# A vision transformer layer: the raw FFN copies move into tT, seven tiles of exponentials, the last t transposes behind gelu 7

## The chip, the cores and the metric

The kernel runs on the 8 NeuronCores of one Trainium2 chip. Each core computes one of eight batch rows; all have the same weights, and nothing passes between them. The time is that of the slowest core in device microseconds. Three runs of the kernel before gave 149.14, 150.56 and 150.68 us, so the median is 150.56 us. The profiled execution is another one, of 150.77 us.

## The reference

```python
h = einsum('bhid,oi,od->bho', x, weighted_sum, weight)        # 8 x 512 x 256, from 1024 inputs a token
h = concatenate([cls_tok, h], axis=1)                         # 513 tokens
h = h + attn(layernorm(h))                                    # 16 heads of 16, causal, softmax, then WO
z = layernorm(h)
logits = z @ router_w + router_b                              # 8 experts, the best 2 are kept
mw = softmax(logits) * mask_of_top2
t = einsum('bsh,ehr->bser', z, w1) * mw[..., None]            # 8 experts x 64
mixed = einsum('bser,erf->bsf', t, w2)                        # 512 -> 1024
out = gelu(mixed) @ lin2_w + lin2_b                           # 1024 -> 256
h = h + out
```

## The kernel before, in words

A core holds its 512 tokens as four tiles of 128, in two halves p = 0 and p = 1 of two tiles each; the class token (CLS) goes with half 0. Where more than bf16 is needed, a matrix is split in a high and a low part, and a product becomes three matmuls (`three`, L408): ACT copies the high part, DVE (or POOL) subtracts it from the original for the low part.

The work is a list of steps. `STREAMS` has some twenty streams of steps with a letter each, and the string `WEAVE` picks from them letter by letter. Every engine walks through this one list and issues its own share of each step, in order; semaphores connect the engines. So the string is the order on every engine. A capital B is a step `exp(1,g,kt)`: PE makes scores of four heads in one of two double banks of PSUM (the ring `scores`), ACT takes their exponentials into one of `PT_SLOTS` tiles `pt` (L961), POOL clears what lies above the diagonal. A letter b is a step of `values(1) + onward(1)`: products with v (`pv`, L599), which free a tile, the sums and divisions, and behind them for half 1 `att`, `wo`, `z2`, `zt2`, `router`, `logits`, two `w1` and two `tt`. A letter f is a step of the FFN.

`tt(p, t)` brings t (one tile of 128 tokens by 512) into columns: PE transposes it in four pieces (L415) into one of two banks (the ring `general`), ACT copies `tT_hi` (L873), DVE subtracts for `tT_lo` (L1051). `tT_hi` and `tT_lo` have a part for each half. `mid(p, f)` is one of eight slices of the FFN's inner 1024 columns: 12 matmuls (L408) that read all tiles of `tT` of that half. In half 0, DVE copies the result out of PSUM (`raw`, L1268), and a step of its own, `gelu(f)`, takes the gelu from there on ACT (L1010), copies `g_hi` (L1012) and lets DVE subtract `g_lo` (L1275). `raw` lies apart for all eight slices, 8 x 258 numbers per partition. In half 1 the gelu reads PSUM. `g`, `g_hi` and `g_lo` have three slots; `gelu(f)` waits until `lin(0, f-3)` has read its slot. `lin(p, f)` is the second matrix of the FFN, 6 matmuls.

The largest distance of an exponential from the products whose tile it takes is set by this line in ACT's `exp_unit`, and the tile by the other:

```python
_, p0, g0, kt0 = last = last_values(EXPS[u - PT_SLOTS])
A.activation(pt[:, u % PT_SLOTS, :, 0:n], ps[:, :, 0:n], ACT.Exp, scale=DK ** -0.5).then_inc(free, 1)
```

Of the kernel before, what the change touches and what calls it, by code (L numbers as in the profile page):

```python
# [13 lines left out]
ACT = mybir.ActivationFunctionType  # L14
AX_X = mybir.AxisListType.X
F32 = mybir.dt.float32
# [4 lines left out]
P = 128  # L21
B, S, IN, DD = 8, 512, 256, 4
D, NH, DK = 256, 16, 16
NE, RK, F = 8, 64, 1024
NT = S // P
KX = IN * DD // P
HT = D // P
NC = NE * RK // P
NF = F // P
HALF = S // 2  # L30
CLS = NT
WIDE = HALF + 2
# [3 lines left out]
HH = NH // 2  # L36
# [10 lines left out]
BLOCKS = {Q_HIGH: (0, 1), Q_LOW: (2,), K_HIGH: (0, 2), K_LOW: (1,)}  # L47
QK_ORDER = (0, 2, 1, 3)
SLOTS = NH // 2
PT_SLOTS = 5  # L50
G_SLOTS = 3
LIN_LAG = 2

# [6 lines left out]
def max_units(qt, hh):  # L60
    w = max(1, 512 // (P * (qt + 1)))
    return [("max", qt, s, w) for s in range(PAIRS * hh, PAIRS * (hh + 1), w)]
# [65 lines left out]
gggwxwogxx rgxowKrxkr worrrxxkxk krrhouKkkk lukzKKKzhl uKKzzKljzj jzhljuujjc  # L128
qhcqjjlmhm hcmqqmvsmm mAvmAlmAam amsmchlmcm acAAmhamaa aAmAsamamA ahcaamaBaa
aaBamaBamc ammhaBBmbb BbbmbabsaB BbaBBabbaB BabblBBblb baaBBbbabb bbbbblabbf  # L130
bbbMbMfbMb MMfbfMbffM bfMffbffbf bfbfffffff ffffffffff ffffff
"""


# [14 lines left out]
def last_values(unit):  # L149

    return ("pv",) + unit[1:4]
# [58 lines left out]
def build(nc, xT, cls_tok, wrow, wsT, wqk, wv, wo, rw, rb, w1, w2, lw, lb, out):  # L210
    ctx = ExitStack()
    with ctx:
        def sb(name, shape, dt=F32):
            return ctx.enter_context(nc.sbuf_tensor(name, shape, dt))

        def sem(name):
            return ctx.enter_context(nc.semaphore(name))

        def overlay(*layouts):

            tensors = []
            for layout in layouts:
                with ExitStack() as own:
                    keep = ctx if layout is layouts[-1] else own
                    tensors += [keep.enter_context(nc.sbuf_tensor(name, shape, dt)) for name, shape, dt in layout]
            return tensors
# [16 lines left out]
        _, x_raw, _, w2_raw, _, lw_raw, x_hi, x_lo, wtok_hi, wtok_lo, w2_hi, w2_lo, lw_hi, lw_lo = overlay(  # L243
            [("over_x_hi", [P, KX, S], F32), ("x_raw", [P, KX, S], F32)],
            [("over_w2_hi", [P, NC, F], F32), ("w2_raw", [P, NC, F], F32), ("over_lw_hi", [P, NF, D], F32), ("lw_raw", [P, NF, D], F32)],
            [("x_hi", [P, KX, S], F32R), ("x_lo", [P, KX, S], F32R), ("wtok_hi", [P, KX, D], F32R), ("wtok_lo", [P, KX, D], F32R)],
            [("w2_hi", [P, NC, F], F32R), ("w2_lo", [P, NC, F], F32R), ("lw_hi", [P, NF, D], F32R), ("lw_lo", [P, NF, D], F32R)])

        tm, tT_hi, tT_lo, aT, cmp1, cmp2, wqk_in, wqk_hi, wqk_lo, wv_in, wv_hi, wv_lo, zT_hi, zT_lo = overlay(
            [("tm", [P, 3, NE * RK], F32), ("tT_hi", [P, 2, NC, WIDE], F32R), ("tT_lo", [P, 2, NC, WIDE], F32R),  # L250
             ("aT", [P, HT, HALF], F32), ("cmp1", [P, 3, NE, NE], BF16), ("cmp2", [P, 3, NE, NE], BF16)],
            [("wqk_in", [P, HT, 2 * D], F32), ("wqk_hi", [P, HT, 2 * D], F32R), ("wqk_lo", [P, HT, 2 * D], F32R),
# [2 lines left out]

        parts, w_row, pt = overlay([("parts", [P, 2, 4, S], F32R), ("w_row", [P, DD, D], F32)], [("pt", [P, PT_SLOTS, 2, 512], F32)])

        warm = sb("warm", [P, P], BF16)
        ws_sb, ones_row, at = overlay([("ws_sb", [P, HT, D], F32), ("ones_row", [P, P], F32)], [("at", [P, NT, D], F32)])

        outT, mT = overlay([("outT", [P, HT, WIDE], F32)], [("mT", [2 * HH, 2, 2, HALF], F32)])

        w1_in, wtok, g, g_hi, g_lo = overlay(
            [("w1_in", [P, HT, NE * RK], F32), ("wtok", [P, 2, HT, D], F32)],
            [("g", [P, G_SLOTS, WIDE], F32), ("g_hi", [P, G_SLOTS, WIDE], F32R), ("g_lo", [P, G_SLOTS, WIDE], F32R)])


        raw = sb("raw", [P, NF, WIDE])
        hn = sb("hn", [P, NT + 1, D])
        z = sb("z", [P, NT + 1, D])  # L270
        stats, mv = sb("stats", [P, NT + 1, 6]), sb("mv", [P, NT + 1, 2])
# [14 lines left out]
            [("z2T_hi", [P, HT, HALF + P], F32R), ("z2T_lo", [P, HT, HALF + P], F32R), ("ot", [P, 2, HALF], F32)])  # L286
        twice = sb("twice", [P, ROWS])
        minus_ones = sb("minus_ones", [P, 1])
        lg, lgT = sb("lg", [P, 2, 3, NE]), sb("lgT", [2 * NE, HALF + P])
        lmax, lsum = sb("lmax", [P, 3]), sb("lsum", [P, 3])  # L290
        rank, mw = sb("rank", [P, 3, NE]), sb("mw", [P, 3, NE])

# [1 line left out]
        def ring(name, banks):  # L294
            return Ring(banks, [sem(f"{name}_full{i}") for i in range(len(banks))], [sem(f"{name}_free{i}") for i in range(len(banks))])

        scores, general, weighted = ring("scores", double), ring("general", bank[0:2]), ring("weighted", bank[2:4])
# [19 lines left out]
        shift_in = [[sem(f"shift_in{p}{hh}") for hh in range(2)] for p in range(2)]  # L317
# [4 lines left out]
        g_ready, g_hi_ready, g_lo_ready, g_used = sem("g_ready"), sem("g_hi_ready"), sem("g_lo_ready"), sem("g_used")  # L322
# [56 lines left out]
        def half_tiles(p):  # L379
            return (2 * p, 2 * p + 1)  # L380

        def routed(p):

            return HALF + P if p == 0 else HALF

        def columns(p):
            return WIDE if p == 0 else HALF

        def mid_ring(p, f):
            return general if p == 0 or f % 2 else mids  # L390

        def g_slot(p, f):
            return (NF * p + f) % G_SLOTS
# [8 lines left out]
        def _(pe):  # L402
# [181 lines left out]
            def pv(p, g, kt):  # L584
# [10 lines left out]
                n, last = HALF - q0, kt == 2 * p + 1  # L595
                slot = EXPS.index(unit) % PT_SLOTS
                for j in range(4):
# [164 lines left out]
        def _(pool):  # L762
# [74 lines left out]
            def exp_unit(p, g, kt):  # L837
                unit = ("exp", p, g, kt)
                if unit in DIAG:

                    n = HALF * (p + 1) - max(HALF * p, kt * P)
                    scores.taken(pool, unit)
                    tiles = pt[:, EXPS.index(unit) % PT_SLOTS, :, 0:2 * n].rearrange("p e (i q) -> p e i q", i=2)[:, :, :, 0:P]
                    G.affine_select(out=tiles, in_=tiles, compare_op=ALU.is_ge, fill=0.0, base=0,  # L844
# [18 lines left out]
        def _(act):  # L863
            A = nc.scalar
# [5 lines left out]
            def part_high(name, dst, src):  # L870

                general.written(act, name)
                A.activation(dst, src(general.at(name)[0]), ACT.Copy).then_inc(split_hi, 1)  # L873
# [75 lines left out]
            def exp_unit(p, g, kt):  # L949
                unit = ("exp", p, g, kt)  # L950
                u = EXPS.index(unit)
                if u >= PT_SLOTS:

                    _, p0, g0, kt0 = last = last_values(EXPS[u - PT_SLOTS])
                    if kt0 == 2 * p0 + 1:
# [4 lines left out]
                n = 2 * (HALF * (p + 1) - max(HALF * p, kt * P))  # L960
                A.activation(pt[:, u % PT_SLOTS, :, 0:n], ps[:, :, 0:n], ACT.Exp, scale=DK ** -0.5).then_inc(free, 1)  # L961

# [16 lines left out]
            def router(p):  # L979
                ps, free = general.written(act, ("router", p))  # L980
                if p == 0:
                    act.wait_ge(small_in, 4 * 16)
                else:
                    general.taken(act, ("logits", 0))
                A.activation(lgT[:, 0:routed(p)], ps[0:2 * NE, 0:routed(p)], ACT.Identity, bias=rb_sb[:, 0:1]).then_inc(free, 1)
# [5 lines left out]

            def tt(p, t):
                i, n = (2, 2) if t == CLS else (t % 2, P)
                part_high(("tt", p, t), tT_hi[:, p, :, P * i:P * i + n], lambda ps: ps[:, 0:NC * n].rearrange("p (c t) -> p c t", c=NC))

            def slot_free(p, f):
# [9 lines left out]
            def gelu(f):  # L1006
                slot = g_slot(0, f)
                slot_free(0, f)
                general.taken(act, ("mid", 0, f))
                A.activation(g[:, slot, :], raw[:, f, :], ACT.Gelu).then_inc(g_ready, 1)  # L1010
                act.wait_ge(g_ready, f + 1)
                A.activation(g_hi[:, slot, :], g[:, slot, :], ACT.Copy).then_inc(g_hi_ready, 1)  # L1012

# [26 lines left out]
        def _(dve):  # L1040
            V = nc.vector
# [5 lines left out]
            def rest_of(name, dst, src, hi):  # L1047

                dve.wait_ge(split_hi, SPLITS.index(name) + 1)
                ps, free = general.written(dve, name)  # L1050
                V.tensor_tensor(dst, src(ps), hi.bitcast(F32), ALU.subtract).then_inc(free, 1)  # L1051
# [125 lines left out]

            def shift(p, hh):

                for qt in half_tiles(p):  # L1180
                    for u in max_units(qt, hh)[-2:]:
                        scores.taken(dve, u)
                tiles, heads = slice(2 * p, 2 * p + 2), slice(HH * hh, HH * (hh + 1))
                m, c = top[:, tiles, heads], cs[:, tiles, heads]
                hi, lo = mhl[:, tiles, hh, :, 0, :], mhl[:, tiles, hh, :, 1, :]
                step(V.tensor_tensor(m, m, c, ALU.max))
                step(V.tensor_copy(hi, by_parity(m)))
                V.tensor_tensor(lo, by_parity(m), hi.bitcast(F32), ALU.subtract).then_inc(mhl_ready, 1)
                V.tensor_tensor(csd[:, tiles, heads], c, m, ALU.subtract).then_inc(csd_ready, 1)
# [70 lines left out]
            def tt(p, t):  # L1260
                i, n = (2, 2) if t == CLS else (t % 2, P)
                cols = slice(P * i, P * i + n)
                rest_of(("tt", p, t), tT_lo[:, p, :, cols], lambda ps: ps[:, 0:NC * n].rearrange("p (c t) -> p c t", c=NC), tT_hi[:, p, :, cols])

            def mid(p, f):
                if p == 0:
                    ps, free = general.written(dve, ("mid", 0, f))
                    V.tensor_copy(raw[:, f, :], ps[:, 0:WIDE]).then_inc(free, 1)  # L1268
                    return
                rest_g(p, f)  # L1270

# [48 lines left out]
```

## Time and profile before

| what | value |
|---|---|
| median of three runs | 150.56 us |
| the profiled execution, its own time | 150.77 us |
| its span on the slowest core (core 3) | 149.0 us |
| spans of the eight cores | 145.5 to 149.0 us |
| PE busy | 136.1 us, 91% |
| DVE busy | 91.7 us, 61% |
| ACT busy | 76.9 us, 52% |
| POOL busy | 42.5 us, 29% |
| chain of waits | PE 71%, DVE 15%, DMA 5%, ACT 2% |

The time is 1.8 us longer than the span of its slowest core. Busy shares are averages over stages with different limits: the loads and token projection up to about 21 us, attention from there, and the FFN from about 102 us. The chain of waits is followed back from the last instruction; an engine's share in it is the part of the span in which it was the one that others waited for.

### The profile page before, as it was taken

The page shows a single profiled execution, that of the slowest core. Times are in us where ns is not written, and L with a number is a line of the kernel's source. Part 1 is how long each engine was busy: PE and PEld are TensorE (multiplying, and loading weights), DVE is VectorE, ACT ScalarE, POOL GpSimd, SP SyncE. Part 2 cuts the span into 40 slices and gives each one's busy share as a digit, 9 for nine tenths or more (in the row PEclk, how much of TensorE's full clock was granted, in tenths as well). Part 3 has the DMA queues.
Part 4 walks back from the last instruction along what each step waited for, and adds up shares of the span by engine and source line. Part 5 has one row for each costly group of instructions (what it writes and reads, how often), then busy time and mean ns, then how long its engine had stood idle before and what let it go on. Part 6 is the DMA issues. An engine that isn't in the chain of part 4 may idle for free.

```text
span 149.0 us, 2806 instructions; the slowest of 8 cores (145.5 to 149.0 us)
## 1 busy us (share of the span) xinstructions
PE 136.1 (91%) x1061; PEld 105.8 (71%) x1061; DVE 91.7 (61%) x210; ACT 76.9 (52%) x143; POOL 42.5 (29%) x61
## 2 busy tenths in 40 slices
PE   6879998878979799999998989999999999999992
PEld 2579997756637474545565547668898989999991
DVE  4597967755684927989899536556386547311220
ACT  2676434647735145576874686571804435453342
POOL 6500321003090129745111331994010250000000
PEclk9999999996899969999999999999999999999999
DMA  4899400997000000000000000000000000020002
GB/s 84 223 302 333 153 4 2 319 281 244 4 0 0 7 0 4 7 0 4 0 4 0 4 4 0 0 4 2 0 0 4 0 0 0 4 71 0 0 2 70
DMA packets 4767, 7.99 MB, mean 54 GB/s; under 512 B 721, under 2 KB 2961, under 8 KB 4754
## 3 DMA queue, kind: packets, MB, share of 16 engines
q1 hardware_dynamic: 4752, 7.81, 17.1%
q8 instruction: 8, 0.13, 0.4%
q14 instruction: 5, 0.04, 0.1%
q10 hardware_dynamic: 2, 0.00, 0.0%
HBM read 7.22 MB, written 0.53 MB: 52 GB/s over the span
## 4 chain that ended last, share of the span: by engine, by line
PE 71%; DVE 15%; DMA 5%; ACT 2%; issue 2%; SPq 1%; POOL 0%; ACTq 0%; DVEq 0%
PE bank L408 35%; PE double L408 10%; DVE top L1176 10%; PE bank L599 5%; PE bank L415 5%; PE double L580 5%; DMA x_raw<-in_x 4%; PE double L561 3%; PE double L481 3%; PE bank L532 2%; PE double L557 2%; DVE ks L1140 2%; DMA qs<-mT 1%; ACT pt L961 1%; DVE raw L1268 1%
## 5 line engine op out<-in xcount | busy, mean ns | idle before, releaser
L1176 DVE TENSOR_REDUCE top<-double 128x2 f32<-128x768 f32 (+3 forms) x22 | 24.1, 1123 | 6.3 <-PE double L561 6.2
L961 ACT ACTIVATE pt<-double 128x1024 f32<-128x1024 f32 (+1 forms) x24 | 20.5, 881 | 13.6 <-PE double L580 13.3
L1275 DVE TENSOR_TENSOR g_lo<-g,g_hi 128x258 fp32r<-128x258 f32 (+1 forms) x16 | 6.8, 424 | 16.4 <-ACT g_hi L1022 14.0
L844 POOL TENSOR_SCALAR_AFFINE_SELECT pt<-pt 128x512 f32<-128x512 f32 x16 | 10.2, 647 | 18.8 <-ACT pt L961 18.8
L408 PE MATMUL bank<-tT_hi,w_hi 128*128 128x258 f32 (+1 forms) x48 | 14.1, 294 | 0.2
L776 POOL TENSOR_TENSOR rstd<-veps,minus_half 128x2 f32<-128x2 f32 (+1 forms) x6 | 4.8, 804 | 31.2 <-DVE veps L1061 31.2
L408 PE MATMUL bank<-tT_lo,w_hi 128*128 128x258 f32 (+1 forms) x48 | 13.5, 282 | 0.0
L408 PE MATMUL bank<-tT_hi,w_lo 128*128 128x258 f32 (+1 forms) x48 | 13.5, 281 | 0.0
L408 PE MATMUL bank<-wtok_hi,x_hi 128*128 128x256 f32 x32 | 10.6, 331 | 1.3 <-DVE x_lo L1102 1.3
L599 PE MATMUL bank<-pt,va 128*32 128x256 f32 (+1 forms) x192 | 11.6, 351 | 0.0
L580 PE MATMUL double<-qs,ks 64*128 64x256 f32 (+1 forms) x96 | 10.2, 312 | 1.3 <-DVE top L1176 0.8
L580 PEld LDWEIGHTS double<-qs,ks 64*128 64x128 f32 x96 | 7.0, 190 | 5.6 <-issue 2.8
L561 PE MATMUL double<-ks,qs 64*128 64x128 f32 (+3 forms) x64 | 10.9, 388 | 0.0
L408 PE MATMUL bank<-wtok_lo,x_hi 128*128 128x256 f32 x32 | 10.2, 320 | 0.0
L408 PE MATMUL bank<-wtok_hi,x_lo 128*128 128x256 f32 x32 | 10.2, 318 | 0.0
L796 POOL TENSOR_TENSOR w_lo<-w_raw,w_hi 128x512 fp32r<-128x512 f32 x8 | 10.1, 1281 | 0.3 <-ACT w_hi L878 0.3
L408 PEld LDWEIGHTS bank<-tT_hi,w_hi 128*128 128x128 f32 x48 | 9.0, 188 | 0.7 <-DVE raw L1268 0.6
L408 PEld LDWEIGHTS bank<-tT_lo,w_hi 128*128 128x128 f32 x48 | 9.1, 189 | 0.0
L408 PEld LDWEIGHTS bank<-tT_hi,w_lo 128*128 128x128 f32 x48 | 9.1, 189 | 0.0
L408 PEld LDWEIGHTS bank<-wtok_hi,x_hi 128*128 128x128 f32 x32 | 7.4, 231 | 2.0 <-issue 2.0
L557 PE MATMUL double<-maskq,identb 128*128 128x128 bf16 (+2 forms) x44 | 7.3, 247 | 1.6 <-DVE top L1176 0.7
L481 PE MATMUL double<-parts,pick 64*128 64x512 f32 x32 | 5.7, 461 | 2.4 <-DVE ks L1140 1.1
(193 smaller groups left out, 351.3 us busy)
## 6 DMA issues: line engine op xcount, KB each, us to landing
w_raw<-in_w SPq DMA_DIRECT2D x1, 2048.0 KB, 10.9
x_raw<-in_x SPq DMA_DIRECT2D x3, 512.0 KB, 9.7
lw_raw<-in_lw SPq DMA_DIRECT2D x1, 1024.0 KB, 13.4
x_raw<-in_x SPq DMA_DIRECT2D x2, 256.0 KB, 5.6
wqk_in<-in_wqk SPq DMA_DIRECT2D x1, 512.0 KB, 10.9
w_in<-in_w SPq DMA_DIRECT2D x1, 512.0 KB, 11.6
out_h<-outT SPq DMA_DIRECT2D x2, 129.0 KB, 2.0
ws_sb<-in_ws SPq DMA_DIRECT2D x1, 256.0 KB, 3.3
```

The lines of the kernel that those rows point to most:

```text
L408: ins = T.matmul(ps, lhs(a), rhs(b), start=first and i == 0, stop=last and i == len(products) - 1, skip_group_check=True)
L415: ins = T.transpose(dst(ps), src, ident[0:n, 0:n])
L481: ins = T.matmul(ps[:, u, :], pick[rows_of(u), which, b, :], parts[rows_of(u), part, tile, :], start=(part == 0), stop=(part == 1))
L557: T.matmul(ps[:, e, 0:w * n].rearrange("p (h n) -> p h n", h=w)[:, :, n - P:n], identb[:, :], maskq[:, :].rearrange("p (a n) -> p a n", a= ...
L561: ins = T.matmul(ps[:, e, i * n:(i + 1) * n], qs[rows_of(e), s0 + i, qt * P:(qt + 1) * P], ks[rows_of(e), s0 + i, 0:n], start=False, stop= ...
L580: ins = T.matmul(ps[:, e, i * n:(i + 1) * n], ks[rows_of(e), 2 * g + i, kt * P:(kt + 1) * P], qs[rows_of(e), 2 * g + i, q0:q0 + n], start= ...
L599: ins = T.matmul(ps[32 * j:32 * j + 32, q0:HALF], va[:, kt, 4 * g + j, :], pt[:, slot, e, i * n:(i + 1) * n], start=(kt == 0), stop=last, ...
L796: G.tensor_tensor(cut(rest), cut(loaded), cut(high).bitcast(F32), ALU.subtract).then_inc(w_part if part == 0 else w_split, 1)
L844: G.affine_select(out=tiles, in_=tiles, compare_op=ALU.is_ge, fill=0.0, base=0, pattern=[[0, 2], [0, 2], [1, P]], channel_multiplier=-1).t ...
L961: A.activation(pt[:, u % PT_SLOTS, :, 0:n], ps[:, :, 0:n], ACT.Exp, scale=DK ** -0.5).then_inc(free, 1)
L1176: V.tensor_reduce(dst, ps[:, :, 0:w * n].rearrange("p e (s n) -> p e s n", s=w), AX_X, ALU.max).then_inc(free, 1)
L1275: V.tensor_tensor(g_lo[:, slot, 0:n], g[:, slot, 0:n], g_hi[:, slot, 0:n].bitcast(F32), ALU.subtract).then_inc(g_lo_ready, 1)
```

## The change

Three things change, and they hang together through the memory.

- `raw` loses its own place. Its slices 0 to 3 go into the part of `tT_hi` that belongs to half 1, slices 4 to 7 into that of `tT_lo`. These parts are written by `tt(1, t)`. So ACT and DVE now wait in `tt(1, t)` until gelu 7 has read its slice (`g_ready`), and the string puts both `tt` of half 1 behind `gelu(7)`.
- `PT_SLOTS` becomes 7. Which exponentials and products follow each other does not change.
- `lgT` (the router's logits) shares its place with `mT` and `outT`; ACT waits in `router(0)` for the DMAs that read `mT`. DVE waits in `shift` for its own reduction of `cst`.

```diff
-PT_SLOTS = 5
+PT_SLOTS = 7
...
-bbbMbMfbMb MMfbfMbffM bfMffbffbf bfbfffffff ffffffffff ffffff
+bbbMbMfbMb MMfbfMbffM bfMffbffbf ffbbffffff ffffffffff ffffff
...
-        tm, tT_hi, tT_lo, aT, cmp1, cmp2, wqk_in, wqk_hi, wqk_lo, wv_in, wv_hi, wv_lo, zT_hi, zT_lo = overlay(
+        _, _, raw_a, _, raw_b, tm, tT_hi, tT_lo, aT, cmp1, cmp2, wqk_in, wqk_hi, wqk_lo, wv_in, wv_hi, wv_lo, zT_hi, zT_lo = overlay(
+            [("over_tm", [P, 3, NE * RK], F32), ("over_tT_hi", [P, NC, WIDE], F32), ("raw_a", [P, NC, WIDE], F32), ("over_tT_lo", [P, NC, WIDE], F32), ("raw_b", [P, NC, WIDE], F32)],
...
-        outT, mT = overlay([("outT", [P, HT, WIDE], F32)], [("mT", [2 * HH, 2, 2, HALF], F32)])
+        lgT, outT, mT = overlay([("lgT", [2 * NE, HALF + P], F32), ("outT", [P, HT, WIDE], F32)], [("mT", [2 * HH, 2, 2, HALF], F32)])
...
-        raw = sb("raw", [P, NF, WIDE])
...
+        def raw(f):
+
+            return (raw_a if f < NC else raw_b)[:, f % NC, :]
...
                 if p == 0:
                     act.wait_ge(small_in, 4 * 16)
+                    for hh in range(2):
+                        act.wait_ge(shift_in[0][hh], 32)
...
             def tt(p, t):
                 i, n = (2, 2) if t == CLS else (t % 2, P)
+                if p == 1:
+                    act.wait_ge(g_ready, NF)
...
-                A.activation(g[:, slot, :], raw[:, f, :], ACT.Gelu).then_inc(g_ready, 1)
+                A.activation(g[:, slot, :], raw(f), ACT.Gelu).then_inc(g_ready, 1)
...
             def shift(p, hh):
 
+                general.taken(dve, ("cst", p))
...
                 cols = slice(P * i, P * i + n)
+                if p == 1:
+                    dve.wait_ge(g_ready, NF)
...
-                    V.tensor_copy(raw[:, f, :], ps[:, 0:WIDE]).then_inc(free, 1)
+                    V.tensor_copy(raw(f), ps[:, 0:WIDE]).then_inc(free, 1)
```

The order on PE ahead of the first FFN slice of half 1, before. The matmuls of `tm` are the transposes of `tt(1,2)` and `tt(1,3)`, those of `g` are `lin(0,4)` and, from the third last row on, `lin(0,5)`:

```order
L415 MATMUL bank<-ident,tm 128x128 [waits general_free1]
L415 MATMUL bank<-ident,tm 128x128 x3
L408 MATMUL double<-g_hi,lw_hi 128x258 [waits g_lo_ready]
L408 MATMUL double<-g_lo,lw_hi 128x258
L408 MATMUL double<-g_hi,lw_lo 128x258
L408 MATMUL double<-g_hi,lw_hi 128x258
L408 MATMUL double<-g_lo,lw_hi 128x258
L408 MATMUL double<-g_hi,lw_lo 128x258
L415 MATMUL bank<-ident,tm 128x128 [waits general_free0]
L415 MATMUL bank<-ident,tm 128x128 x3
L408 MATMUL double<-g_hi,lw_hi 128x258 [waits g_lo_ready]
```

And in the changed kernel:

```order
L412 MATMUL double<-g_hi,lw_hi 128x258 [waits g_lo_ready]
L412 MATMUL double<-g_lo,lw_hi 128x258
L412 MATMUL double<-g_hi,lw_lo 128x258
L412 MATMUL double<-g_hi,lw_hi 128x258
L412 MATMUL double<-g_lo,lw_hi 128x258
L412 MATMUL double<-g_hi,lw_lo 128x258
L419 MATMUL bank<-ident,tm 128x128 [waits general_free1]
L419 MATMUL bank<-ident,tm 128x128 x3
L419 MATMUL bank<-ident,tm 128x128 [waits general_free0]
L419 MATMUL bank<-ident,tm 128x128 x3
L412 MATMUL double<-g_hi,lw_hi 128x258 [waits g_lo_ready]
```

`lin(0,4)` now comes first, and the two transposes follow each other; the number of matmuls is the same.

The order on ACT at the same place, before; `g<-raw` are gelu 6 and gelu 7, `g<-double` is the first gelu of half 1:

```order
L1010 ACTIVATE g<-raw 128x258 [waits general_free0,g_used]
L1012 ACTIVATE g_hi<-g 128x258 [waits g_ready]
L873 ACTIVATE tT_hi<-bank 128x4x128 [waits general_full1]
L873 ACTIVATE tT_hi<-bank 128x4x128 [waits general_full0]
L1010 ACTIVATE g<-raw 128x258 [waits general_free0,g_used]
L1012 ACTIVATE g_hi<-g 128x258 [waits g_ready]
L1020 ACTIVATE g<-double 128x256 [waits mids_full0,g_used]
```

And in the changed kernel:

```order
L1018 ACTIVATE g<-raw_b 128x258 [waits general_free0,g_used]
L1020 ACTIVATE g_hi<-g 128x258 [waits g_ready]
L1018 ACTIVATE g<-raw_b 128x258 [waits general_free0,g_used]
L1020 ACTIVATE g_hi<-g 128x258 [waits g_ready]
L877 ACTIVATE tT_hi<-bank 128x4x128 [waits general_full1,g_ready]
L877 ACTIVATE tT_hi<-bank 128x4x128 [waits general_full0,g_ready]
L1028 ACTIVATE g<-double 128x256 [waits mids_full0,g_used]
```

The two copies of `tT_hi` changed places with gelu 7 and its `g_hi`, and each has a wait more. On DVE the two `tT_lo` stand behind the `g_lo` of gelu 7 in the same way:

```order
L1286 TENSOR_TENSOR g_lo<-g,g_hi 128x258 [waits g_hi_ready] x2
L1059 TENSOR_TENSOR tT_lo<-bank,tT_hi 128x4x128 [waits general_full1,split_hi,g_ready]
L1059 TENSOR_TENSOR tT_lo<-bank,tT_hi 128x4x128 [waits general_full0,split_hi,g_ready]
L1286 TENSOR_TENSOR g_lo<-g,g_hi 128x256 [waits g_hi_ready] x8
```

Before, one `g_lo` stood ahead of them and one behind, ahead of the eight of half 1. The exponentials keep their places on ACT; their second wait now names products that stand two tiles further back, and two of them lose it.

## Rows read from the trace of the kernel before

**Rows 1.** Cores: span and mean granted TensorE clock of a core.

```profile
core 3: 149.0 us, clock 0.977
core 4: 145.5 us, clock 1.000
```

**Rows 2.** Chain that ended last, in order of time: start us, us, what.

```profile
66.42 0.05 DVEq L195
...
127.26 0.08 issue
127.34 2.38 PE double L408 x18
```

**Rows 3.** Stretches, core 3: length, busy of PE, PEld, DVE, ACT, POOL, PEclk, DMA.

```profile
32.00:34.00 2.00, 1.38 (x10) 0.88 (x10) 1.28 (x2) 0.82 (x1) 0.00 (x0) 1.00 0.96 307
...
36.00:38.00 2.00, 2.00 (x11) 2.00 (x11) 0.44 (x2) 1.13 (x2) 0.50 (x1) 0.50 0.10 31
...
52.00:54.00 2.00, 2.00 (x11) 1.86 (x9) 0.61 (x4) 0.55 (x1) 0.67 (x1) 0.50 0.00 0
...
127.00:146.00 19.00, 18.90 (x157) 18.43 (x155) 4.04 (x10) 7.59 (x20) 0.00 (x0) 1.00 0.05 15
```

**Rows 4.** Waits: who waited for whom, us in total, times, longest us.

```profile
ACT pt L961 <- PE double L580: 13.3, 12, 3.1
...
PEld double L557 <- ACT pt L961: 1.6, 3, 0.7
```

**Rows 5.** Timeline of ACT: start us, us, instruction, times [idle before <-releaser].

```profile
93.74 1.94 ACT L961 ACTIVATE pt<-double 128x1024 f32<-128x1024 f32 x2 [0.62 <-PE double L580]
...
97.44 1.51 ACT L961 ACTIVATE pt<-double 128x1024 f32<-128x1024 f32 x2
```

**Rows 6.** Timeline of PE: products with v of the last two groups.

```profile
93.80 1.07 PE L599 MATMUL bank<-pt,va 128*32 128x256 f32 x16
...
97.44 0.86 PE L599 MATMUL bank<-pt,va 128*32 128x256 f32 x16
```

**Rows 7.** Timeline of PE: end of lin(0,3), transposes, lin(0,5), end of lin(0,6).

```profile
122.38 0.28 PE L408 MATMUL double<-g_hi,lw_lo 128*128 128x258 f32 x1
...
124.08 0.60 PE L415 MATMUL bank<-ident,tm 128*128 128x128 f32 x4
...
125.23 0.60 PE L415 MATMUL bank<-ident,tm 128*128 128x128 f32 x4
125.59 0.36 PE L408 MATMUL double<-g_hi,lw_hi 128*128 128x258 f32 x1
...
126.98 0.28 PE L408 MATMUL double<-g_hi,lw_lo 128*128 128x258 f32 x1
```

**Rows 8.** Timeline of DVE: tT_lo and its next, tm of tile 3, second tT_lo.

```profile
99.56 0.69 DVE L1051 TENSOR_TENSOR tT_lo<-bank,tT_hi 128x512 fp32r<-128x512 f32 x1 [1.29 <-ACT tT_hi L873]
100.17 0.29 DVE L1199 TENSOR_TENSOR num<-bank,ocls 128x136 f32<-128x136 f32 x1
...
124.35 0.69 DVE L1257 TENSOR_TENSOR tm<-bank,mw 128x512 f32<-128x512 f32 x1 [0.56 <-PE bank L408]
...
126.51 0.69 DVE L1051 TENSOR_TENSOR tT_lo<-bank,tT_hi 128x512 fp32r<-128x512 f32 x1 [0.46 <-ACT tT_hi L873]
```

**Rows 9.** Timeline of ACT: gelus 0 and 1, gelu 6, second tT_hi, gelu 7.

```profile
106.56 0.42 ACT L1010 ACTIVATE g<-raw 128x258 f32<-128x258 f32 x1
107.01 0.42 ACT L1012 ACTIVATE g_hi<-g 128x258 fp32r<-128x258 f32 x1
107.34 0.40 ACT L1010 ACTIVATE g<-raw 128x258 f32<-128x258 f32 x1
...
122.70 0.42 ACT L1010 ACTIVATE g<-raw 128x258 f32<-128x258 f32 x1 [1.24 <-PE double L408]
...
125.87 0.60 ACT L873 ACTIVATE tT_hi<-bank 128x512 fp32r<-128x512 f32 x1 [0.55 <-PE bank L415]
126.37 0.41 ACT L1010 ACTIVATE g<-raw 128x258 f32<-128x258 f32 x1
```

More of the change, by code:

```diff
@@ L288, in build @@
         minus_ones = sb("minus_ones", [P, 1])
-        lg, lgT = sb("lg", [P, 2, 3, NE]), sb("lgT", [2 * NE, HALF + P])
+        lg = sb("lg", [P, 2, 3, NE])
         lmax, lsum = sb("lmax", [P, 3]), sb("lsum", [P, 3])
```

## The prediction

> **What bounds the kernel now.** I read the cores first, then the chain of waits, then the stretches, and only then the two places that the change touches. The slowest core took 149.0 us with a mean granted clock of 0.977, and the quickest 145.5 us at 1.000 [rows 1], so some 3.5 us of the span depend on the clock of the core that happens to be last. The chain of waits runs mostly through PE. After 127 us nothing but PE is in it: its last piece of waiting, 0.08 us at 127.26, stands just ahead of the first matmuls of `mid(1,0)` at 127.34 us [rows 2]. From 127 to 146 us PE is busy for 18.90 of 19 us at clock 1.00 [rows 3]. So whatever delays `mid(1,0)` delays the end by as much, and whatever happens on ACT or DVE before it costs nothing unless PE is made to wait.
>
> **Seven tiles of exponentials.** A tile less would make ACT's exponentials wait for the products with v; two tiles more can only give back a wait that is there. The table of waits puts all idle time of ACT before an exponential, 13.3 us in 12 waits, to PE's score matmuls (L580), none to the products that free a tile (L599) [rows 4]. The written order says why: of the 19 exponentials from the sixth on, 17 stand behind the products that free their tile on PE already, and PE works in order, so their scores are the later event. The two others are `exp(1,3,1)` and `exp(1,3,3)`, each second in a pair. The first pair runs on ACT from 93.74 to 95.68 us; the two are alike, so the second begins near the middle, 94.7 [rows 5]. The products it needs are the first four of sixteen that start at 93.80 and end at 94.87 [rows 6], so a quarter of the time, with the length of a matmul added, has them done by about 94.4. In the second pair the products start at 97.44 and end at 98.30 [rows 6], and their first four are done near 98.0; the second exponential, which is the shorter one, begins past the middle of 97.44 to 98.95, after 98.2 [rows 5]. Neither wait is the last to end. I take **0** for this part. Its bounds are 0 and what PE loses to exponentials that are late: 1.6 us, from three waits of its weight loads [rows 4].
>
> The written order makes no use of the two tiles either: the order of exponentials and products is the same string as before.
>
> **Raw copies in the second half of tT.** The eight copies out of PSUM (L1268) and the eight gelus that read them keep their shapes and their places on DVE and ACT; only addresses differ. Cost 0, and no reason for a gain. What it does cost is the new rule that `tT` for half one may not be written until gelu 7 has read its raw values, and the new order that follows.
>
> **The transposes behind gelu 7.** Before, PE did `tt(1,2)` at 124.08, `lin(0,4)`, `tt(1,3)` at 125.23, `lin(0,5)` from 125.59 and `lin(0,6)` up to the last matmul at 126.98 [rows 7], and `mid(1,0)` at 127.34 [rows 2]. That start hung on DVE: the second `tT_lo` began at 126.51 and took 0.69 us [rows 8], and `mid(1,0)` began 0.83 us after that start. PE itself was free from about 127.10, 0.12 us behind the start of its last matmul, so 0.24 us were lost.
>
> Now worked out in the new order, from the first event that can't move, the end of `w1(1,3)` ahead of 124.08:
> - `lin(0,4)` takes the place at 124.08. Its six matmuls are as those of `lin(0,5)` in spacing, 0.12 us; the last starts near 124.68 and ends 0.28 us later, 124.96.
> - gelu 7 needs the slot that `lin(0,4)` frees. For gelu 6 the same step was 122.38 + 0.28 = 122.66 on PE [rows 7] to 122.70 on ACT [rows 9]: 0.04 us. So gelu 7 starts at **125.00** instead of 126.37.
> - From a gelu's start to that of its `g_hi` copy is 0.45 us (106.56 to 107.01), from there to ACT's next start 0.33 us (107.01 to 107.34) [rows 9]. The first `tT_hi` starts at 125.78. PE's part of it is ready: `tt(1,2)` follows `lin(0,4)` at 124.80 and takes 0.36 us, as from 125.23 to 125.59 [rows 7].
> - From one `tT_hi` to the next start on ACT is 0.50 us (125.87 to 126.37) [rows 9], so the second starts at 126.28 and, at 0.60 us, ends at 126.88. Its transposes follow `tm` for tile 3, which ends at 124.35 + 0.69 = 125.04 [rows 8], so they are through by 125.6 or so.
> - DVE starts `tT_lo` 0.04 us after `tT_hi` ends (125.87 + 0.60 = 126.47 to 126.51 [rows 8, 9]): the first at 126.42. The next can start 0.61 us later, as from 99.56 to 100.17 [rows 8]: **127.03**. This is later than 126.88 + 0.04, so it is DVE that ends last. `g_lo` of gelu 7 lies ahead of both, between 125.9 and 126.3, and delays neither.
> - `mid(1,0)` starts 0.83 us behind, at **127.86** instead of 127.34: **+0.52 us**.
>
> Meanwhile PE has `tt(1,3)` until about 125.55 and then 1.51 us of `lin(0,5)` and `lin(0,6)` (125.59 to 126.98 + 0.12 [rows 7]), so it is free at about 127.05 and stands still for 0.8 us where it stood 0.24. Put differently: the two `lin` behind the transposes are the cover, as before, but the copies that they have to cover now begin behind gelu 7 and its `g_hi`, and come back to back. The lower bound is 0 (the copies come in time for PE as before); the upper is 0.52 plus 0.05 us for each of four added waits, 0.72. A wait that gets a semaphore instruction of its own cost DVE 0.05 us at 66.42 [rows 2]; here most of them can pass while ACT or DVE is still waiting, so I add 0.05 and take **+0.57**.
>
> **Waits added elsewhere.** `shift` gets one more wait, for DVE's own earlier reduction, met long before. Four times 0.05 us [rows 2], of which the one at 66.42 lies on the chain: **+0.05**, between 0 and 0.2. The router's copy on ACT waits for DMAs that landed long before: 0 to 0.1 us on ACT beside other work of PE, taken as 0. Behind it there queue only exponentials, which wait for PE.
>
> **Sum.** 0 + 0 + 0.57 + 0.05 = +0.62 us. On the profiled execution's 150.77 us (149.0 us span and 1.8 us around it) this makes 151.4. That execution lies 0.2 us above the median of the three runs shown, 150.56, so I say **151.2 us**, 0.4% slower. What can be told from no change here is about 1%.
>
> **Rivals.**
> 1. *The tiles were the limit, and the exponentials run ahead.* What PE loses to late exponentials is the 1.6 us that its weight loads wait for one [rows 4]; if two tiles more give all of it back, the result is 151.2 - 1.6 = 149.6 us. For it speaks only that these gaps repeat; against it that ACT's release is PE's own scores each time [rows 4]. Chance 0.06. The Trainium skill, Perfetto Trace Analysis, Optimization Strategy, says that the same gap repeating on the engine that should be saturated can mean that buffers for the next tile are too few; by that rule this rival would be the likely case.
> 2. *The tail is covered.* If ACT and DVE go through the copies some 0.5 us quicker than I string them, `mid(1,0)` starts as before and the result is 150.6 us. Against it: each step above is a start-to-start distance of this trace. Chance 0.12.
> 3. *The clock falls in the last stage*, the case on the slower side. PE would stand still for 0.8 us near 127 us, then run alone on the path. After the gaps of the earlier stage (PE busy for 1.38 of 2 us from 32 to 34) this core ran at 0.50 from 36 to 38 us, and again from 52 to 54 [rows 3], that is at 1.2 instead of 2.4 GHz. Core 3 lost 3.5 us to core 4 [rows 1] with these two drops, 1.75 us each: 151.2 + 1.75 = 152.9 us. It decides if the one gap is enough to bring a drop; against it that PE is nearly full behind it (18.90 of 19 us [rows 3]) and, with `lin` and `w1` without a pause, ahead of it, while the earlier stage had gap after gap. Chance 0.10. The Trainium skill, Perfetto Trace Analysis, Matmul Optimizations, asks for matmuls back to back, because the engine scales its power by utilization; by that sentence a new gap is a risk in itself.
>
> The forecast has the remaining 0.72.
>
> **Numbers.** Forecast and rival 2 lie within 1%, save for a few in a hundred where the measurement or the clock of the last core carries the forecast beyond it. Faster by over 1%: 0.06 + 0.01 = 0.07. Slower by over 1%: 0.10 + 0.03 = 0.13. Within 1%: 0.80. The range reaches from rival 1 at 149.6, which is also what the lowest run of 149.14 becomes with 0.5 us more, to 152.0: the highest run, 150.68, with the upper bounds of 0.72 and 0.2, and 0.4 for a core that loses a little more to its clock. Rival 3 is left out above.
>
> **What would show it.** ACT: gelu 7 ahead of both `tT_hi`, some 1.4 us earlier; the copies 0.4 to 1.1 us later. DVE: the two `tT_lo` back to back, the second near 127.0 on a core like this. PE: a wait of some 0.8 us for DVE ahead of `mid(1,0)`, and nothing changed before 124 us. Waits of exponentials: again PE's L580, near 13 us. I am wrong if PE's idle time ahead of `mid(1,0)` stays at 0.2 us, if the exponentials' waits shrink by a microsecond, or if the clock is below 1.00 after 127 us.

## The result: 1.8% slower, in a part that the prediction had priced at nothing

The changed kernel took 153.26 us (median of four runs, 152.42 to 153.78) against 150.62 us for the kernel before; the ratio is 1.0176, with a 95% interval of 1.0112 to 1.0239. The forecast was 151.2 us, 0.4% slower, with a range up to 152.0 us. Ratios, here and below, compare only executions in the quicker of the two states that the chip shows, so they can differ a little from the ratio of two medians.

The cores of the changed kernel's profiled execution, with span and mean granted clock, answer to [rows 1]:

```profile
core 0: 149.6 us, clock 0.966
core 1: 145.5 us, clock 0.997
core 2: 149.5 us, clock 0.977
core 3: 146.6 us, clock 0.997
core 4: 149.8 us, clock 0.977
core 5: 147.1 us, clock 0.997
core 6: 148.1 us, clock 0.974
core 7: 149.8 us, clock 0.966
```

Cores 1, 3 and 5, which kept their clock, took 145.5 to 147.1 us; the five that lost it took 148.1 to 149.8. So two questions stand apart: what a core loses at full clock, and why more of them lose the clock.

**At full clock.** The first event that both kernels have in common after the loads, DVE's first `ks`, serves as zero. From there to DVE's last `g_lo` core 4 of the kernel before took 109.47 us, and cores 1, 3 and 5 of the changed one 110.32 to 110.39: 0.9 us more. They come in two places. One is the tail. The timelines of ACT, DVE and PE on core 1 of the changed kernel (start us, us, instruction, times, idle before and what ended it) answer to [rows 2], [rows 8] and [rows 9]:

```profile
120.93 0.42 ACT L1018 ACTIVATE g<-raw_b 128x258 f32<-128x258 f32 x1 [1.41 <-PE double L412]
121.38 0.42 ACT L1020 ACTIVATE g_hi<-g 128x258 fp32r<-128x258 f32 x1
121.71 1.07 ACT L877 ACTIVATE tT_hi<-bank 128x512 fp32r<-128x512 f32 x2
...
120.29 0.69 DVE L1266 TENSOR_TENSOR tm<-bank,mw 128x512 f32<-128x512 f32 x1 [0.55 <-PE bank L412]
...
122.38 1.29 DVE L1059 TENSOR_TENSOR tT_lo<-bank,tT_hi 128x512 fp32r<-128x512 f32 x2
...
123.81 0.36 PE L412 MATMUL double<-tT_hi,w_hi 128*128 128x256 f32 x1 [0.61 <-DVE tT_lo L1059]
```

From `tm` of tile 3 to `mid(1,0)` it is 123.81 - 120.29 = 3.52 us; before it was 127.34 - 124.35 = 2.99 [rows 2, 8]. The 0.53 us are the tail that was forecast. The other 0.4 us lie 60 us earlier, in a stage that should not have changed.

**The early place.** Four lines of core 4 of the kernel before, one engine after the other. They show the third `shift`: DVE's subtract for `mhl` (L1188) and its subtract for `csd` (L1189), POOL's select on the tile of `exp(0,2,1)` (L844), and PE's transposes that wait for `mhl` (L415).

```profile
63.25 0.17 DVE L1188 TENSOR_TENSOR mhl<-top,mhl 128x16 fp32r<-128x16 f32 x1
63.35 0.61 DVE L1189 TENSOR_TENSOR csd<-cs,top 128x16 f32<-128x16 f32 x1
...
63.29 0.65 POOL L844 TENSOR_SCALAR_AFFINE_SELECT pt<-pt 128x512 f32<-128x512 f32 x1 [1.46 <-ACT pt L961]
...
63.48 0.39 PE L415 MATMUL bank<-ident,mhl 128*16 128x128 f32 x2 [0.23 <-DVE mhl L1188]
```

The same on core 1 of the changed kernel, with the division (L1214) and the select on the next tile behind it:

```profile
62.47 0.64 DVE L1197 TENSOR_TENSOR mhl<-top,mhl 128x16 fp32r<-128x16 f32 x1
63.03 0.16 DVE L1198 TENSOR_TENSOR csd<-cs,top 128x16 f32<-128x16 f32 x1
...
63.68 0.70 DVE L1214 TENSOR_TENSOR at<-num,rden 128x128 f32<-128x128 f32 x1
...
62.45 0.64 POOL L848 TENSOR_SCALAR_AFFINE_SELECT pt<-pt 128x512 f32<-128x512 f32 x1 [1.41 <-ACT pt L965]
63.60 0.64 POOL L848 TENSOR_SCALAR_AFFINE_SELECT pt<-pt 128x512 f32<-128x512 f32 x1 [0.52 <-ACT pt L965]
...
63.17 0.39 PE L419 MATMUL bank<-ident,mhl 128*16 128x128 f32 x2 [0.70 <-DVE mhl L1197]
```

Before, DVE begins its subtract 0.04 us ahead of POOL and takes 0.17 us; what follows it, `csd`, is held for 0.61 us, but nothing on PE waits for that. In the changed kernel POOL begins 0.02 us ahead, and it is `mhl` that is held for 0.64 us. PE waits 0.70 us instead of 0.23 for its transposes. The second select holds the division likewise, 0.70 us, and DVE's next reduction comes 0.4 us late. The order of the first pair is the same on all eight cores of each kernel: DVE is 0.03 to 0.04 us ahead before, POOL 0.02 us ahead now. The subtract of 16 columns, which reads two operands from SBUF, did not run while POOL's select did. The Trainium skill, SBUF — State Buffer, Who interferes with whom, says that a DVE instruction with two SBUF inputs contends with a GpSimd instruction that reads SBUF, and that issue order decides who blocks. The trace agrees: 0.64 against 0.17 us for the same subtract, with POOL ahead and with DVE ahead. In the kernel before DVE is also 0.01 to 0.02 us ahead at the second select; there the division takes its 0.29 us, and the select 0.77 to 0.78 us instead of its usual 0.64.

Why is POOL earlier? With seven tiles `exp(0,2,1)` and `exp(0,3,0)` no longer wait for products, since they are the sixth and seventh exponential. From the end of their last score matmul to their start ACT took 0.10 us on all eight cores before, 0.04 us on all eight now. The scores of the sixth exponential, with the sixth and seventh (x2), first on core 4 of the kernel before, then on core 1 of the changed one:

```profile
62.08 0.44 PE L580 MATMUL double<-qs,ks 64*128 64x128 f32 x4
62.62 1.76 ACT L961 ACTIVATE pt<-double 128x512 f32<-128x512 f32 x2 [0.39 <-PE double L580]
...
61.30 0.44 PE L584 MATMUL double<-qs,ks 64*128 64x128 f32 x4
61.78 1.75 ACT L965 ACTIVATE pt<-double 128x512 f32<-128x512 f32 x2 [0.33 <-PE double L584]
```

The scores end at 62.52 and at 61.74. The wait that fell away had long been met, as the products that it names stand ahead of these scores on PE; taking it away saves its own 0.06 us.

**The clock.** On the cores that lost it, the granted clock fell behind that gap. Stretches of core 4 of the changed kernel (length, busy us of PE, PEld, DVE, ACT and POOL with their instructions, PEclk, DMA share, GB/s) answer to [rows 3]:

```profile
64.00:66.00 2.00, 1.31 (x14) 0.78 (x18) 1.86 (x7) 1.78 (x4) 1.10 (x2) 0.98 0.00 0
66.00:68.00 2.00, 2.00 (x16) 1.00 (x16) 1.22 (x3) 0.15 (x1) 0.82 (x2) 0.50 0.02 8
68.00:70.00 2.00, 2.00 (x18) 1.25 (x18) 1.25 (x2) 1.65 (x3) 0.72 (x1) 0.50 0.00 0
70.00:72.00 2.00, 2.00 (x22) 1.01 (x20) 1.61 (x4) 1.19 (x2) 0.00 (x0) 0.50 0.00 0
72.00:74.00 2.00, 2.00 (x16) 1.10 (x12) 1.02 (x5) 1.08 (x2) 0.00 (x0) 0.81 0.00 0
```

PE is busy for 1.31 of 2 us and then runs at 1.2 GHz for 6.8 us. Five of the eight cores have this drop, four for 6.8 us and one for 3.4. Cores 1, 3 and 5 have the same gap, 0.69 to 0.70 us, and keep their clock; what decides which cores fall was not found. No core of the kernel before has one at this place; its drops lie at 34, 49 and 52 us. The exponentials' waits are as forecast: on cores 1 and 4 13.3 us for PE's scores, as in [rows 4].

### The profile page after: what moved, and what is told of

It reads as the page before. It is cut to its first block, busy times and chain, and to the rows that moved or that the text cites. A ratio compares the mean times of both kernels' runs of the same rounds, so it can differ in the third digit from the quotient of the medians.

```text
span 149.6 us, 2809 instructions; the slowest of 8 cores (145.5 to 149.8 us)
## 1 busy us (share of the span) xinstructions
PE 135.8 (91%) x1061; PEld 104.7 (70%) x1061; DVE 92.1 (62%) x210; ACT 76.7 (51%) x143; POOL 42.5 (28%) x61
## 4 chain that ended last, share of the span: by engine, by line
PE 69%; DVE 13%; DMA 6%; ACT 4%; issue 3%; SPq 1%; POOL 0%; ACTq 0%; DVEq 0%
PE bank L412 34%; PE double L412 9%; DVE top L1184 7%; PE bank L603 7%; PE bank L419 5%; PE double L584 4%; DMA x_raw<-in_x 3%; PE double L565 3%; PE double L485 3%; DMA qs<-mT 3%; PE bank L536 2%; PE double L561 2%; DVE ks L1148 2%; ACT pt L965 1%; SPq L750 1%
## 5 line engine op out<-in xcount | busy, mean ns | idle before, releaser
L603 PE MATMUL bank<-pt,va 128*32 128x256 f32 (+1 forms) x192 | 12.9, 383 | 0.0
L565 PE MATMUL double<-ks,qs 64*128 64x128 f32 (+3 forms) x64 | 11.4, 403 | 0.0
L412 PE MATMUL bank<-wtok_hi,x_hi 128*128 128x256 f32 x32 | 10.1, 316 | 1.4 <-DVE x_lo L1110 1.4
L584 PEld LDWEIGHTS double<-qs,ks 64*128 64x128 f32 x96 | 7.5, 197 | 5.3 <-issue 2.8
L412 PE MATMUL bank<-wtok_lo,x_hi 128*128 128x256 f32 x32 | 9.6, 300 | 0.0
L412 PE MATMUL bank<-wtok_hi,x_lo 128*128 128x256 f32 x32 | 9.6, 299 | 0.0
L412 PEld LDWEIGHTS bank<-wtok_hi,x_hi 128*128 128x128 f32 x32 | 6.8, 211 | 2.1 <-issue 2.1
```

The costliest lines, as they stand in the source:

```text
L412: ins = T.matmul(ps, lhs(a), rhs(b), start=first and i == 0, stop=last and i == len(products) - 1, skip_group_check=True)
L565: ins = T.matmul(ps[:, e, i * n:(i + 1) * n], qs[rows_of(e), s0 + i, qt * P:(qt + 1) * P], ks[rows_of(e), s0 + i, 0:n], start=False, stop= ...
L584: ins = T.matmul(ps[:, e, i * n:(i + 1) * n], ks[rows_of(e), 2 * g + i, kt * P:(kt + 1) * P], qs[rows_of(e), 2 * g + i, q0:q0 + n], start= ...
L603: ins = T.matmul(ps[32 * j:32 * j + 32, q0:HALF], va[:, kt, 4 * g + j, :], pt[:, slot, e, i * n:(i + 1) * n], start=(kt == 0), stop=last, ...
```

## Experiments

The theory (A) is a race: one wait less lets POOL's select overtake DVE's subtract, PE's gap grows by 0.47 us, and the clock falls. Rivals: the longer gap ahead of `mid(1,0)` costs the clock (B, a rival of the prediction), the drops are chance (C), or the new places and waits cost it (D). What is told of the places of drops is from one profiled execution of each kernel with its eight cores; the mean clock of every core is on record for every execution, and is counted at the end of this section.

**The one wait, taken from the kernel before.**

```diff
-                if u >= PT_SLOTS:
+                if u > PT_SLOTS:
```

> The kernel before, with one wait less: the sixth exponential, exp(0,2,1), no longer waits for the products that free its tile. Nothing else changes. Theory A (the race): ACT begins it some 0.06 us earlier, POOL's select behind it begins 0.02 us ahead of DVE's subtract for mhl in shift(1,0) instead of 0.03 us behind, the subtract takes 0.64 us instead of 0.17 on all cores, the next reduction comes 0.4 us later, and the granted clock falls behind it (some 65 us) on about half of the cores: ratio 1.010 to 1.016. Rival B (the longer gap ahead of mid(1,0) costs the clock): ratio 1.000, as that place is as before. Rival C (the clock drops of the changed kernel were chance): ratio 1.002, with the 0.4 us alone.

Measured: 1.0155 (1.0080 to 1.0229). Within the intervals this is as much as the whole change costs (1.0176), by dropping a wait that never had to be waited for. On core 4, DVE:

```profile
62.77 0.64 DVE L1188 TENSOR_TENSOR mhl<-top,mhl 128x16 fp32r<-128x16 f32 x1
```

The subtract is held on all eight cores, and three of them drop their clock 1.4 to 1.7 us behind its start. B is out as the cause, since the tail is as before (3.00 us from `tm` to `mid(1,0)`).

**The one wait, given back to the changed kernel.**

```diff
+                if u == 5:
+                    act.wait_ge(pv_done, 1)
                 ps, free = scores.written(act, unit)
```

> The changed kernel, with the one wait given back to exp(0,2,1); seven tiles and everything else as changed. Theory A: the subtract takes 0.17 us again, no core loses its clock near 65 us, and only the 0.52 us ahead of mid(1,0) remain: ratio 1.003 to 1.006 against the kernel before. Rival B: 1.015 or more, with the clock below 1.00 as in the changed kernel. Rival C: 1.003 to 1.018, whatever the subtract does.

Measured: 1.0068 (1.0033 to 1.0102), a little above what was expected. The reason stands in core 1's timeline, DVE and then PE:

```profile
63.59 0.18 DVE L1199 TENSOR_TENSOR mhl<-top,mhl 128x16 fp32r<-128x16 f32 x1
...
64.78 0.73 DVE L1216 TENSOR_TENSOR at<-num,rden 128x128 f32<-128x128 f32 x1
...
63.83 0.39 PE L419 MATMUL bank<-ident,mhl 128*16 128x128 f32 x2 [0.23 <-DVE mhl L1199]
```

The subtract is quick again and PE's gap is 0.23 us; no core drops its clock near 65 us. But `exp(0,3,0)` still lacks its wait, so the second select still holds the division, and the 0.4 us of DVE stay. The two collisions are thus apart: the second costs 0.4 us at full clock, the first costs the clock.

**The string alone, and the changed kernel with five tiles.**

```diff
-bbbMbMfbMb MMfbfMbffM bfMffbffbf bfbfffffff ffffffffff ffffff
+bbbMbMfbMb MMfbfMbffM bfMffbffbf ffbbffffff ffffffffff ffffff
```

> The kernel before, with the changed string alone: both tt of half one behind gelu 7, no copies moved, five tiles. Theory A: mid(1,0) 0.5 us later, PE idle for 0.7 to 0.8 us ahead of it, clock as before: ratio 1.003 to 1.005. Rival B: the clock is lost: 1.012 or more. Rival C: 1.003.

```diff
-PT_SLOTS = 7
+PT_SLOTS = 5
```

> The changed kernel with five tiles of exponentials instead of seven; raw copies, string and added waits as changed. Theory A: as with the one wait given back, since exp(0,2,1) waits again: subtract 0.17 us, ratio 1.003 to 1.006. Rival D (the places of the raw copies, or the waits added to shift and to the router, are what costs): 1.012 or more.

Measured: 1.0028 (0.9981 to 1.0075) and 1.0029 (0.9989 to 1.0070). Both lose some 0.4 us at full clock and have no drop near 65 us. The places of the raw copies and the added waits cost the tail 0.04 us at most (3.52 us from `tm` to `mid(1,0)` with them, 3.48 with the string alone) and no clock (D is out), and the gap of the tail does not cost the clock (B again).

**The gap filled.** Five matmuls of zeros run in the changed kernel while PE waits for the late subtract. Their results are not used.

```diff
             def shifted(p, hh):
+                if (p, hh) == (1, 0):
+                    for _ in range(5):
+                        T.matmul(bank[2][:, HALF:2 * HALF], warm[:, :], zeros(2), start=True, stop=True, skip_group_check=True)
```

> The changed kernel, and five matmuls of zeros (128x256, about 0.1 us each, results unused) that PE runs in the gap ahead of the shift transposes of the second half, where it waits 0.70 us for the late subtract. Both collisions of DVE with POOL stay. Theory A1 (PE's longer gap there is what costs the clock): no core drops near 65 us, ratio 1.005 to 1.008, as with the one wait given back. Theory A2 (the clock falls for another reason that goes with the collision): drops near 65 us on about half of the cores, ratio 1.015 to 1.019.

Measured: 1.0003 (0.9976 to 1.0030). On core 1, DVE and then PE:

```profile
63.53 0.64 DVE L1200 TENSOR_TENSOR mhl<-top,mhl 128x16 fp32r<-128x16 f32 x1
64.73 0.71 DVE L1217 TENSOR_TENSOR at<-num,rden 128x128 f32<-128x128 f32 x1
...
63.46 0.72 PE L572 MATMUL bank<-warm 128*128 128x256 bf16 x5
64.22 0.39 PE L419 MATMUL bank<-ident,mhl 128*16 128x128 f32 x2
```

Both collisions are there, and the transposes come as late, yet no core drops its clock near 65 us. What cost the clock is that PE stood still, not that work came late. The ratio is better than expected by half a per cent, though the profile still has the 0.9 us at full clock; the medians, 151.00 and 150.60 us, lie nearer to what was expected. Why, stays open.

**The gap without the collision.** In the kernel before, both selects wait for DVE (the edit of the next experiment), and an instruction whose result is not used holds DVE instead.

```diff
+        hold = sb("hold", [P, 6])
...
                 step(V.tensor_copy(hi, by_parity(m)))
+                if (p, hh) == (1, 0):
+                    V.bn_stats(hold[:, :], hn[:, 2:4, :].rearrange("p t d -> p (t d)")[:, 0:384])
```

> The kernel before, with POOL's selects of exp(0,2,1) and exp(0,3,0) made to wait until DVE is through with csd and with the division, so that they can't collide, and one statistics instruction of 0.4 to 0.5 us ahead of the subtract in the third shift, result unused. PE's gap ahead of the shift transposes grows to about 0.6 us with no collision; DVE's next reduction is about in time, as csd is no longer held. Theory A1: the clock falls near 65 us on some cores, ratio 1.006 to 1.015. Theory A2 (it takes the collision): clock as before, ratio 0.998 to 1.002.

Measured: 1.0114 (1.0067 to 1.0160). PE, DVE and the stretches of core 5:

```profile
65.32 0.39 PE L416 MATMUL bank<-ident,mhl 128*16 128x128 f32 x2 [0.69 <-DVE mhl L1195]
...
65.11 0.16 DVE L1195 TENSOR_TENSOR mhl<-top,mhl 128x16 fp32r<-128x16 f32 x1
...
64.00:66.00 2.00, 1.18 (x10) 0.78 (x10) 1.73 (x9) 1.86 (x3) 0.52 (x1) 1.00 0.00 0
66.00:68.00 2.00, 2.00 (x18) 0.95 (x16) 1.20 (x2) 0.34 (x2) 1.37 (x3) 0.58 0.03 8
```

The same gap of 0.69 us, the subtract not held by POOL, and the clock falls on this core as in the changed kernel. So the gap alone can do it. It is one core of eight in this profile, fewer than there; the count over all executions, at the end of this section, says more on how often.

**The selects made to wait.** In the changed kernel, and in the kernel before:

```diff
                     scores.taken(pool, unit)
+                    if unit == ("exp", 0, 2, 1):
+                        pool.wait_ge(csd_ready, nth(("shift", 1, 0)) + 1)
+                    if unit == ("exp", 0, 3, 0):
+                        pool.wait_ge(at_ready, BACKS.index(("back", 0, 0)) + 1)
```

> The changed kernel with the same two selects of POOL made to wait for DVE's csd and division. Theory A: subtract 0.17 us, division 0.29 us, no drop near 65 us, only the 0.52 us ahead of mid(1,0) remain, less some 0.2 us that csd no longer loses: ratio 1.001 to 1.004. If the selects come too late for the products with v, 0.2 us more.

> The kernel before with the two selects of POOL ordered behind DVE's csd and division, nothing else. Theory A: csd 0.17 us instead of 0.61, the next reduction up to 0.4 us earlier, some of it reaches the end: ratio 0.997 to 1.000. If the selects hold up the products with v: 1.000 to 1.002.

Measured: 0.9993 (0.9959 to 1.0027) for the changed kernel and 1.0023 (0.9990 to 1.0056) for the one before. Two waits on POOL take the loss of clock out of the change. The tail stays: from `tm` to `mid(1,0)` it is 3.52 us, and the last `g_lo` at full clock comes 109.80 to 109.96 us after the first `ks`, 0.4 us later than before; the ratio, a little better than the expected 1.001 to 1.004, does not resolve so little. The division, expected at 0.29 us, takes 0.43. The kernel before gains nothing from the two waits: `csd` takes 0.17 us and DVE's next reduction comes 0.26 us earlier, but on core 4 the last `g_lo` at full clock only 0.04 us (109.43 against 109.47 after the first `ks`).

**All gaps filled.** If gaps of PE cost the clock, the kernel before pays for its own: in its profile the drops lie at 34, 49 and 52 us. Here PE runs 29 matmuls of zeros in the gaps that its trace shows between 22 and 63 us, 2 to 5 in each; the changed kernel gets the same, with 5 instead of 2 in the last gap. The third kernel has only the last 2.

```diff
+            def fill_gap(n, cols=slice(0, HALF)):
+                for _ in range(n):
+                    T.matmul(bank[2][:, cols], warm[:, :], zeros(2), start=True, stop=True, skip_group_check=True)
...
                 if j == QK_ORDER[0]:
+                    if half == 0:
+                        fill_gap(5)
...
             def zt(pair):
+                if pair:
+                    fill_gap(3)
...
                 half, b = divmod(i, 2)
+                fill_gap(5 if half == 0 else 2)
...
                 n = P * (qt + 1)
+                if (qt, s0) == (1, 6):
+                    fill_gap(5)
...
             def shifted(p, hh):
+                if (p, hh) == (1, 0):
+                    fill_gap(2, slice(HALF, 2 * HALF))
```

> The kernel before with 29 matmuls of zeros (128x256, results unused) that PE runs in its gaps between 22 and 63 us: 5 ahead of qk(0,0), 3 ahead of the z transposes of the second half, 5 and 5 ahead of stack 0 and 1, 2 and 2 ahead of stack 2 and 3, 5 ahead of max(1,6,2), 2 ahead of the shift transposes of the second half. Each stays within the gap that stands there. Theory A1 (PE's gaps cost the clock): the drops near 34, 42 and 50 us go as well, all cores keep 1.00 to the end, and the slowest core is as quick as an undisturbed one: ratio 0.984 to 0.993. Rival A2 (the drops come from something else, and the filling of one gap helped by chance): drops as before, ratio 0.998 to 1.003.

> The changed kernel with the same matmuls of zeros in the same gaps, and 5 instead of 2 ahead of the shift transposes. Theory A1: no drops; what is left of the change is its undisturbed part, 0.8 to 0.9 us: ratio to the kernel before 0.990 to 0.999, and 1.005 to 1.007 to the filled kernel before. Rival A2: 1.015 or more against the kernel before.

> The kernel before with 2 matmuls of zeros in the 0.23 us gap ahead of the shift transposes of the second half, nothing else. If the kernel before also loses its clock near 65 us in some executions, which its one profile doesn't show, the ratio is 0.993 to 0.998, and the filled variant of the changed kernel (1.0003) is explained by it. If it doesn't, 0.999 to 1.001.

Measured: 0.9895 (0.9861 to 0.9930) for the kernel before with all gaps filled, 148.39 us; 0.9941 (0.9914 to 0.9969) for the changed one, 149.48 us; 1.0060 (1.0019 to 1.0101) with the last gap of the kernel before filled alone. The cores of the first:

```profile
core 0: 146.2 us, clock 1.000
core 1: 144.6 us, clock 1.000
core 2: 145.9 us, clock 1.000
core 3: 146.4 us, clock 1.000
core 4: 146.3 us, clock 1.000
core 5: 145.4 us, clock 0.996
core 6: 145.0 us, clock 0.998
core 7: 145.8 us, clock 0.996
```

No core drops its clock on the way, and this kernel beats both. With the clock held, the change costs 0.9941 / 0.9895 = 1.005, close to the 0.9 us that it loses at full clock. The third missed: 0.993 to 0.998 or 0.999 to 1.001 was expected, and its medians (150.65 and 150.48 us) lie nearer to that than its ratio does. Its one profile has the times of the kernel before at full clock and no drop near 65 us. What makes it slower, if anything does, was not found.

Over all kernels, the drop near 65 us stands in the profile of three, on 5, 3 and 1 of their cores: the changed one, the one without the wait, and the one with DVE held. They are the three in which PE stands still for some 0.7 us ahead of those transposes. In the other ten, on 80 cores, there is none.

The mean clock over a whole execution says the same for all executions. In the profiles a core that spends 3.4 us at half clock on its way has some 0.988, one that spends 6.8 us there 0.977; 0.949 to 0.97 takes more, as on cores 0 and 7 of the changed kernel. With each core of each execution as a case, such a mean stands in 12 of 32 cases of the changed kernel, in 25 of 48 without the wait, in 25 of 96 with DVE held, and in none of 688 of the kernel before, nor of 832 of the nine variants whose gap there is shorter. So the drops are not chance (C is out), and the gap without the collision costs the clock often too, though less often than with it; whether the collision adds something of its own stays open.

## Why the prediction was wrong

- **Seven tiles: the step that failed.** It said that no exponential waited for its tile, which is right, and concluded 0. Its bounds ran from 0 to a gain, with no loss. What was missed is that a wait which is met still takes time: two exponentials shed 0.06 us each, and that was enough to reverse the order of two instructions that lay 0.04 us apart and did not run together. The wait of the sixth exponential alone, taken from the kernel before, cost 1.0155, from a median of 150.46 to one of 152.66 us. I had seen in the order that two exponentials lose their wait, and asked only what it could give back.
- **The stage before 124 us was taken as unchanged**, because its instructions are. The trace of the kernel before had the sign: the third `csd` at 0.61 us where the three others take 0.17.
- **The tail** was right in mechanism and size. Forecast from `tm` of tile 3: gelu 7 after 0.65 us, first `tT_lo` after 2.07, `mid(1,0)` after 3.51. Measured: 0.64, 2.09 and 3.52. PE's wait there is 0.61 us by its row; counted as in the prediction, from 0.12 us behind the start of PE's last matmul, it is 0.77, where 0.8 was named. The added waits cost some 0.04 us (3.52 against 3.48 with the string alone), where I had put 0.05.
- **The clock rival** had the right kind of mechanism in the wrong place. The gap of the tail grew as forecast and cost no clock in the profile of the string alone; the gap at 63 us was of about the same size, in a stage with other gaps around it, and did. The price of 1.75 us a drop was too high, as it came from spans: from the first `ks` to the last `g_lo` core 3 of the kernel before, with two drops, took 111.95 us, 2.5 us more than core 4. The change's 2.6 us are thus some 0.9 us at full clock, which the three undisturbed cores agree on, and the rest is put down to the clock of the slowest core.
- **Waits in `shift` and in the router**: 0.05 us were put on the chain. The reduction ahead of the third `shift` and the subtract behind it stand as far apart as before, so it was 0.
- **The rival of the tiles as the limit** (149.6 us) is out: the exponentials waited for PE's scores for 13.3 us before and after. The Trainium skill, Perfetto Trace Analysis, Optimization Strategy, says that a repeated gap can mean too few buffers; here the gaps repeated, PE's scores ended them, and two buffers more left them as they were. The Trainium skill, Perfetto Trace Analysis, Matmul Optimizations, asks for matmuls back to back because power is scaled by utilization; the trace agrees, as with five matmuls of zeros in one gap no core dropped its clock near 65 us, where five of eight had.

## What to carry to other kernels

Where a change moves anything by a few hundredths of a microsecond, even by dropping a wait that is always met, look for pairs of DVE and POOL instructions that start close together: an instruction that takes three times as long as its like can be the sign of such a pair, and a semaphore can set the order in it, as the two waits on POOL did here (1.0176 became 0.9993). A gap of PE has two prices, its length and what the clock does behind it, and here the second was the larger. Where the time is that of the slowest of eight cores, filling short gaps with matmuls of zeros can pay: here it brought the kernel before to 0.9895.

## What the runs showed of the hardware that I had not expected

A wait that is already met costs ACT 0.06 us when it stands as a second wait ahead of an instruction: 0.10 against 0.04 us from the last score matmul to the exponential, on all cores of the kernels with and without it. A gap of 0.70 instead of 0.23 us on PE, behind a stretch in which it was busy for 1.77 to 1.88 of every 2 us (58 to 64 us, core 4 of the changed kernel), was followed on five of eight cores by 3.4 or 6.8 us at half clock. Matmuls of zeros kept the clock: with 29 of them in the gaps no core of the kernel before dropped it on the way, and the ratio was 0.9895.
